# Second attention's scores from 32 rows of a head, two heads together, instead of block-diagonal keys

## The chip, the core and the metric

The program runs on one core of one Trainium2 chip. Time is device time of one execution in microseconds (us). A core has TensorE (PE), VectorE (DVE), ScalarE (ACT), GpSimd (POOL) and SyncE (SP), which issue their instructions in program order and wait for each other on semaphores. PE writes to eight banks of PSUM of 128 partitions x 512 f32.

## What is computed

The input x is 16 images of 16 x 16 tokens of 128 channels. Three stages follow each other, each added to its input: a windowed attention of 16 heads on the group-normed image ("first attention", windows of 64 tokens, with position bias and masks), an attention over the tokens, and a mixture of 8 experts. The change touches the second:

```python
b, n, c = x.shape                      # 16, 256, 128
qkv = x @ w_qkv + b_qkv                # x is layer-normed
qkv = qkv.reshape(b, n, 3, H, DH)      # H = 8 heads of DH = 16
q, k, v = [jnp.transpose(qkv[:, :, i], (0, 2, 1, 3)) for i in range(3)]
attn = jnp.einsum('bhqd,bhkd->bhqk', q, k) * scale
attn = jax.nn.softmax(attn, axis=-1)
out = jnp.einsum('bhqk,bhkd->bhqd', attn, v)
```

## The kernel before

All five engines run one software pipeline, written out by hand: `pipeline` calls `iteration` for i = -2 to 20, and each call works on eight images in different stages at once. X normalizes image i + 2, G projects keys, queries and values of image i + 1, **A** is first attention of image i, **M** the projections between the attentions of image i - 1, **Bm** second attention of image i - 2, **R** its output (i - 3), L and K the routing to experts (i - 4, i - 5). An iteration has eight steps, `for n in range(8)`, on every engine; second attention handles head n of its image in step n. The order in which the `if` blocks stand in a step is the order of the instructions on that engine. After the pipeline come 39 tiles of the experts and the output, which the change leaves alone.

The way of one head of second attention, with the lines of the profile:

1. PE, L1178: four matmuls make the 256 x 256 scores of head n in a bank, pSB for even heads, pSA for odd ones. Queries and keys are kept as a rounded high part and a low rest, both f32r. `q1` holds 64 rows of high parts and 64 of low ones for four heads; so that one head comes out, the keys `kbd1` are block-diagonal: each head has its own copy of 128 rows in which only its 2 x 16 rows are not zero.
2. DVE, L936: the maximum of each row (`mxb`). ACT, L694: exponentials into `pb`, in two halves, with sums. DVE, L828: reciprocal (`rcb`). POOL, L538: product.
3. PE, L1209, two steps later: transposes of `pb` into pTB. ACT, L708: copy of pTB to `ptb` (`tb_ev` counts it), at the end of the step. PE, L1225: product with the values into pOB, two heads at a time.

The block-diagonal keys are made by DMA: M writes its keys to `kst1` (ACT L636, DVE L927, step 6), and SP issues eight transfers an image (L433), a head each, to `kbd1`, which POOL has zeroed once (L505). PE waits for them before the image's first score (semaphores `k1_dma`, L1175). M's queries come in step 7: ACT L665 writes them rounded to all rows of `q1`, DVE L901 replaces the lower 64 rows by the rest.

First attention shares banks with it. At steps 0 and 4 PE makes the scores of two groups of heads (L1197, 64 small matmul pieces in tiles of 32 rows x 64 columns) in pSA and pTA; DVE adds bias and mask from there to `pa` (L951, two additions), takes the maximum (L973), and subtracts it (L979); ACT takes the exponential (L684); DVE sums (L991). ACT also copies keys and queries of G (L606, L611), values (L653) and the transposed `pta` (L714). An f32 matmul shows as two instructions in the profile, one on f32r as one.

What sets the order in step n of the kernel before, on PE: the score of head n; at steps 0 and 4 first attention's scores; key or query projection of G if n is odd; transposes of head n - 2; the projection if n is even; the values of two heads; then the small matmuls of the other stages. On DVE at step n: small work of the other stages; maximum of head n; at steps 0 and 4 the two additions; L973, reciprocal of head n, L979 at even n; L991, its reciprocal and that of head n at odd n. ACT's exponential of head n stands before its copy of pTB.

## Time and profile before

| | |
|---|---|
| median of three runs | 802.85 us (801.0 to 803.87) |
| profiled execution, its own time | 801.29 us |
| its span, first to last instruction | 799.5 us |
| mean granted clock of TensorE | 0.921 of 2.4 GHz |
| PE busy | 651.6 us (82%) |
| DVE busy | 546.9 us (68%) |
| ACT busy | 506.0 us (63%) |
| POOL busy | 472.8 us (59%) |
| DMA queue of SP | 22.8% of the 16 engines' span |

Busy time is that of an engine's instructions without overlaps. The pipeline with both attentions fills about 74 to 600 us of the span, the experts 635 to 760. Idle time stands before the instruction that ended it, with the one that released it ("issue" where the profile shows none).

### The profile page before, as it was taken

To read this page: it belongs to the slowest core of one execution; us is meant where nothing else is said; L and a number is where in the kernel's file an instruction comes from. 1 tells how busy PE (TensorE), PEld (TensorE's weight loads), DVE (VectorE), ACT (ScalarE), POOL (GpSimd) and SP (SyncE) were. 2 spreads that over 40 slices of the span, in tenths; PEclk is the share of its full clock that TensorE was granted. 3 is DMA by queue.
4 is the path that set the end of the run, shared out by engine and by line. 5 is a ranking of instruction groups with operands and counts; after the bars stand their busy time and mean duration, and the time that the engine had idled before them with its cause. 6 is when DMAs were issued, how large, how long until landed. Compare 5 with 4: busy or idle time off the path is not lost. (4 is left out here: it accounts for less than half of the span.)

```text
span 799.5 us, 19821 instructions
## 1 busy us (share of the span) xinstructions
PE 651.6 (82%) x6838; PEld 531.2 (66%) x6838; DVE 546.9 (68%) x1593; ACT 506.0 (63%) x1427; POOL 472.8 (59%) x524
## 2 busy tenths in 40 slices
PE   2787988989899998988999999887775099999910
PEld 2566776767777786766777777766553078888810
DVE  5666767768898887978788798995443245565622
ACT  3455877767778776768777788766551056666600
POOL 6354655555757767566676756756544416666645
PEclk9688999989999999999999999999896579999975
DMA  7002103030412303133140422403462113333248
GB/s 210 14 2 35 20 17 81 22 89 8 101 30 80 91 26 101 20 89 63 47 108 8 101 39 71 106 12 93 96 228 86 49 46 85 93 89 86 76 128 218
DMA packets 54218, 59.26 MB, mean 74 GB/s; under 512 B 10370, under 2 KB 49410, under 8 KB 53602
## 3 DMA queue, kind: packets, MB, share of 16 engines
q1 hardware_dynamic: 44918, 45.65, 22.8%
q0 software_dynamic: 4544, 9.38, 3.4%
q10 hardware_dynamic: 4656, 2.95, 1.3%
q8 instruction: 56, 0.92, 0.5%
q14 instruction: 44, 0.36, 0.2%
HBM read 36.00 MB, written 28.64 MB: 81 GB/s over the span
## 5 line engine op out<-in xcount | busy, mean ns | idle before, releaser
L538 POOL TENSOR_TENSOR pb<-pb,rcb 128x512 f32<-128x512 f32 x128 | 152.0, 1188 | 172.9 <-DVE rcb L828 172.5
L583 POOL DMA_INDIRECT ysl<-yo,dst x78 | 74.7, 957 | 62.1 <-DVE yo L1110 46.1
L694 ACT ACTIVATE pb<-pSB,mxb 128x256 f32<-128x256 f32 x128 | 59.6, 470 | 49.1 <-DVE mxb L936 48.5
L1209 PE MATMUL pTB<-ident,pb 128*128 128x128 f32 x512 | 80.9, 282 | 11.7 <-ACT ptb L708 9.1
L546 POOL TENSOR_TENSOR pa<-pa,rca 128x512 f32<-128x512 f32 x64 | 66.8, 1044 | 32.3 <-DVE rca L1001 32.3
L708 ACT ACTIVATE ptb<-pTB 128x512 f32<-128x512 f32 x128 | 77.4, 604 | 5.3 <-PE pTB L1209 4.3
L714 ACT ACTIVATE pta<-pTA 128x512 f32<-128x512 f32 x64 | 38.5, 602 | 64.5 <-PE pTA L1294 64.3
L694 ACT ACTIVATE pb<-pSA,mxb 128x256 f32<-128x256 f32 x128 | 59.9, 480 | 22.6 <-DVE mxb L936 22.4
L572 POOL DMA_INDIRECT slots<-rec,slot x64 | 63.1, 986 | 17.5 <-issue 16.8
L1225 PE MATMUL pOB<-ptb,v 128*32 128x256 f32 x512 | 72.9, 408 | 0.0
L1209 PEld LDWEIGHTS pTB<-ident,pb 128*128 128x128 f32 x512 | 58.7, 143 | 16.2 <-issue 11.2
L1178 PE MATMUL pSB<-kbd,q 128*128 128x256 f32 x256 | 45.5, 300 | 20.8 <-issue 19.7
L936 DVE TENSOR_REDUCE mxb<-pSB 128x2 f32<-128x512 f32 x64 | 43.7, 683 | 26.1 <-PE pSB L1178 25.9
L1084 DVE COPY xs<-pG 128x256 f32<-128x256 f32 x39 | 16.6, 425 | 58.3 <-PE pG L1363 58.3
L1178 PEld LDWEIGHTS pSB<-kbd,q 128*128 128x128 f32 x256 | 35.7, 191 | 29.2 <-issue 26.8
L979 DVE TENSOR_TENSOR pa<-pa,mxa 128x512 f32<-128x512 f32 x64 | 53.8, 840 | 0.3
L1137 PE MATMUL pG<-xnh,w0h 128*128 128x256 f32 x120 | 41.8, 348 | 12.2 <-ACT v L653 6.2
L1269 PE MATMUL pOA<-pta,v 128*64 128x64 f32 x1024 | 45.9, 234 | 7.2 <-ACT t2f L676 5.9
L936 DVE TENSOR_REDUCE mxb<-pSA 128x2 f32<-128x512 f32 x64 | 44.0, 688 | 10.1 <-PE pSA L1178 8.4
L991 DVE TENSOR_REDUCE sma<-pa 128x8 f32<-128x512 f32 x64 | 43.7, 683 | 10.1 <-ACT pa L684 9.3
L1269 PEld LDWEIGHTS pOA<-pta,v 128*64 128x64 f32 x1024 | 37.2, 143 | 18.4 <-issue 14.3
L1294 PE MATMUL pTA<-ident,pa 128*128 128x128 f32 x256 | 41.7, 288 | 8.8 <-POOL pa L546 6.9
(214 smaller groups left out, 1983.0 us busy)
## 6 DMA issues: line engine op xcount, KB each, us to landing
slots<-sel_dram SPq DMA_DIRECT2D x16, 1040.0 KB
kbd<-kst SPq DMA_DIRECT2D x128, 64.0 KB
xt<-slots SPq DMA_DIRECT2D x39, 130.0 KB, 2.2
...
```

The source lines that it names most:

```text
L538: pool.tensor_tensor(pb[:, b, :, :], pb[:, b, :, :], rcb[:, b, :].unsqueeze(2).to_broadcast([128, 2, TOK]), ALU.mult).then_inc(sb_nrm, 1)
L546: pool.tensor_tensor(pa[:, u, :, :], pa[:, u, :, :], rca[:, b, :].unsqueeze(2).to_broadcast([128, 8, WIN]), ALU.mult).then_inc(sa_nrm, 1)
L572: pool.indirect_dma_start(slots, bass.IndirectOffsetOnAxis(ap=slot[:, K.par, k, s:s + 1], axis=0), rec[:, K.par, s, k, :], None).then_inc( ...
L583: pool.indirect_dma_start(ysl, bass.IndirectOffsetOnAxis(ap=dst[:, t % YB, n:n + 1], axis=0), yo[:, t % YB, n, :], None).then_inc(y_dma[t ...
L694: last = a.activation(pb[:, b, qc, :], (pSB, pSA)[n % 2][:, qc * TOK:(qc + 1) * TOK], ACT.Exp, bias=mxb[:, b, qc:qc + 1], accum_out=smb[:, ...
L708: a.activation(ptb[:, k % 3, :, :], pTB[:, :].rearrange("p (a b) -> p a b", a=2), ACT.Copy).then_inc(tb_ev, 1)
L936: v.tensor_reduce(mxb[:, b1, :], bank[:, :].rearrange("p (a k) -> p a k", a=2), AX.X, ALU.max, negate=True).then_inc(sb_max, 1)
L979: v.tensor_tensor(pa[:, u, :, :], pa[:, u, :, :], mxa[:, b, :].unsqueeze(2).to_broadcast([128, 8, WIN]), ALU.subtract).then_inc(sa_sub, 1)
L1178: mm = pe.matmul((pSB, pSA)[n % 2][:, qc * TOK:(qc + 1) * TOK], q1[:, Bm.par, n // 4, qc * 128:(qc + 1) * 128], kbd1[Bm.par][:, part, n // ...
L1209: mm = pe.transpose(pTB[:, kc * TOK + qc * 128:kc * TOK + (qc + 1) * 128], pb[:, k % PBUFS, qc, kc * 128:(kc + 1) * 128], ident[:, :])
L1225: mm = pe.matmul(pOB[r:r + PAD1, g * TOK:(g + 1) * TOK], v1[:, J.par, kc, h * PAD1:(h + 1) * PAD1], ptb[:, h % 3, kc, :], start=(kc == 0), ...
L1269: mm = pe.matmul(pOA[WIN * jj:WIN * jj + WIN, w * WIN:(w + 1) * WIN], v0[:, J.par, w, jj, u, :, :].rearrange("p a d -> p (a d)"), pta[:, u ...
```

## The change

The columns of the projection are reordered, so that a head of second attention has 32 adjacent rows, 16 high and 16 low, both in `q1` and in the keys. Keys are now stored by image (`k1`, two parts), and a score is made of matmuls with 32 rows: `q1[r:r+32]` and `k1[r:r+32]`, r = 32 (h % 4). Block-diagonal keys, their transfers, their waits and the two memsets are gone. Heads n and n + 1 are made together at even n, piece by piece in turn, in pSB and pSA, behind the transposes and the even projection; the wait is for the exponentials of all heads below n. First attention's scores move from pSA to pTB, with pTA as before: they wait for ACT's copy of the last transposes out of pTB (of head 5 of the image before at step 0, of head 1 at step 4), and the transposes behind them wait for DVE's first addition. DVE makes its two additions ahead of the maximum. ACT writes the queries times `is_low` (1 on low rows, 0 on high ones), DVE then subtracts them on all 128 rows. In the setup the biases are loaded in 16 pieces instead of 2, and ACT reorders the weights.

```diff
-C0_DMAS, C1_DMAS, F_DMAS = (2 + NCH) * 16, 8 * 16, 16
+C0_DMAS, C1_DMAS, F_DMAS = (2 + NCH) * 16, 22 * 16, 16
...
+        is_low = sb("is_low", [128, 1])
+        bq1l = sb("bq1l", [C, 2])
...
+        w1p = sa_("w1p", [C, W1COLS])
...
         q1 = sa_("q1", [128, 2, 2, TOK], f32r)
-        kst1 = sa_("kst1", [128, 2, 2, TOK], f32r)
-        kbd1 = [sa_(f"kbd1_{p}", [128, 2, 2, 4, TOK], f32r) for p in range(2)]
+        k1 = sa_("k1", [128, 2, 2, 2, TOK], f32r)
...
             sp.dma_start(w1s, w1).then_inc(d_c1, 16)
-            sp.dma_start(bq1s[:, :], bq1).then_inc(d_c1, 16)
-            sp.dma_start(bk1s[:, :], bk1).then_inc(d_c1, 16)
+            for r in range(4):
+                for t in range(2):
+                    rows, of_head = slice(PAD1 * r + D1 * t, PAD1 * r + D1 * t + D1), slice(64 * t + D1 * r, 64 * t + D1 * r + D1)
+                    sp.dma_start(bq1s[rows, :], bq1[of_head, :]).then_inc(d_c1, 16)
+                    sp.dma_start(bk1s[rows, :], bk1[of_head, :]).then_inc(d_c1, 16)
             sp.dma_start(bv1s[:, :], bv1).then_inc(d_c1, 16)
             sp.dma_start(rws[:, :], rw).then_inc(d_c1, 16)
             sp.dma_start(rbs[:, :, :], rb.partition_broadcast(128)).then_inc(d_c1, 16)
...
-                if M is not None:
-
-
-                    wait(sp, m_klo, M.j + 1)
-                    if M.j < 2:
-                        sp.wait_ge(z_k1, M.j + 1)
-                    for h in range(8):
-                        rows = slice(D1 * h, D1 * h + D1)
-                        sp.dma_start(kbd1[M.par][rows, :, :, h % 4, :].bitcast(f32), kst1[rows, :, :, :].bitcast(f32))\
-                          .then_inc(k1_dma[M.par], 16)
...
-                if X is not None and X.j in (2, 3):
-                    pool.memset(kbd1[X.par][:, :, :, :, :].bitcast(f32), 0.0).then_inc(z_k1, 1)
...
                         a.wait_ge(m_k, M.j + 1)
 
-                        wait(a, k1_dma[(M.par + 1) % 2],
-                             (M.half + M.par) * 128 if M.j > 0 else 0)
+                        wait(a, sb_mm, (M.j - 1) * BU)
                         for g in range(2):
-                            last = a.activation(kst1[:, 0, g, :], pM[:, g * TOK:(g + 1) * TOK], ACT.Identity,
+                            last = a.activation(k1[:, M.par, 0, g, :], pM[:, g * TOK:(g + 1) * TOK], ACT.Identity,
                                                 bias=bk1s[:, g:g + 1])
                         last.then_inc(m_khi, 1)
...
                         a.wait_ge(m_q, M.j + 1)
                         if M.j == 0:
-                            a.wait_ge(c_bq, 1)
+                            a.wait_ge(z_low, 2)
                         wait(a, sb_mm, (M.j - 1) * BU)
                         for g in range(2):
                             last = a.activation(q1[:, M.par, g, :], pM[:, g * TOK:(g + 1) * TOK], ACT.Identity,
-                                                bias=bq1x[:, g:g + 1])
+                                                scale=is_low[:, 0:1], bias=bq1l[:, g:g + 1])
                         last.then_inc(m_qhi, 1)
...
                 if i == -1:
                     a.wait_ge(d_c1, C1_DMAS)
 
-                    a.activation(w1s[:, 0:QK1], w1s[:, 0:QK1], ACT.Copy, scale=SCALE1).then_inc(c_w1s, 1)
+                    for k in range(2):
+                        for t in range(2):
+                            a.activation(w1p[:, k * QK1:(k + 1) * QK1].rearrange("p (g r t d) -> p g r t d", g=2, t=2, d=D1)
+                                         [:, :, :, t, :],
+                                         w1s[:, k * QK1:(k + 1) * QK1].rearrange("p (g t r d) -> p g t r d", g=2, t=2, d=D1)
+                                         [:, :, t, :, :], ACT.Copy, scale=(SCALE1, 1.0)[k])
+                    a.activation(w1p[:, 2 * QK1:], w1s[:, 2 * QK1:], ACT.Copy).then_inc(c_w1s, 1)
                     a.wait_ge(c_w1s, 1)
-                    a.activation(w1h[:, :], w1s, ACT.Copy).then_inc(c_w1h, 1)
+                    a.activation(w1h[:, :], w1p[:, :], ACT.Copy).then_inc(c_w1h, 1)
                     a.activation(bq1x[:, :], bq1s[:, :], ACT.Copy, scale=SCALE1).then_inc(c_bq, 1)
...
                         v.wait_ge(m_qhi, M.j + 1)
                         for g in range(2):
-                            last = v.scalar_tensor_tensor(q1[64:, M.par, g, :], pM[64:, g * TOK:(g + 1) * TOK],
-                                                          bq1x[64:, g:g + 1], q1[64:, M.par, g, :].bitcast(f32),
+                            last = v.scalar_tensor_tensor(q1[:, M.par, g, :], pM[:, g * TOK:(g + 1) * TOK],
+                                                          bq1x[:, g:g + 1], q1[:, M.par, g, :].bitcast(f32),
                                                           ALU.add, ALU.subtract)
                         last.then_inc(m_qlo, 1)
...
                         v.wait_ge(m_khi, M.j + 1)
                         for g in range(2):
-                            last = v.scalar_tensor_tensor(kst1[:, 1, g, :], pM[:, g * TOK:(g + 1) * TOK],
-                                                          bk1s[:, g:g + 1], kst1[:, 0, g, :].bitcast(f32),
+                            last = v.scalar_tensor_tensor(k1[:, M.par, 1, g, :], pM[:, g * TOK:(g + 1) * TOK],
+                                                          bk1s[:, g:g + 1], k1[:, M.par, 0, g, :].bitcast(f32),
                                                           ALU.add, ALU.subtract)
                         last.then_inc(m_klo, 1)
...
+                    if A is not None and n % 4 == 0:
+
+                        if A.j == 0 and n == 0:
+                            v.wait_ge(c_bias, 1)
+                        for u, bank in ((n // 2, pTB), (n // 2 + 1, pTA)):
+                            v.wait_ge(sa_mm, A.j * AU + (u + 1))
+                            wait(v, ta_mm, (A.j - 1) * AU + (u + 1))
+                            v.tensor_tensor(pa[:, u, :, :].rearrange("p (r c) k -> p r c k", r=2),
+                                            bank[:, :].rearrange("p (r c k) -> p r c k", r=2, c=NCH),
+                                            bias0[:, :, :, :].rearrange("p r x y -> p r (x y)").unsqueeze(2)
+                                            .to_broadcast([128, 2, NCH, WIN]), ALU.add).then_inc(sa_add, 1)
                     if Bm is not None:
                         bank, b1 = (pSB, pSA)[n % 2], n % PBUFS
                         v.wait_ge(sb_mm, Bm.j * BU + (n + 1))
...
-                    if A is not None and n % 4 == 0:
-
-                        if A.j == 0 and n == 0:
-                            v.wait_ge(c_bias, 1)
-                        for u, bank in ((n // 2, pSA), (n // 2 + 1, pTA)):
...
                     v.wait_ge(c_w1h, 1)
-                    v.tensor_tensor(w1l[:, :], w1s, w1h[:, :].bitcast(f32), ALU.subtract).then_inc(c_w1l, 1)
+                    v.tensor_tensor(w1l[:, :], w1p[:, :], w1h[:, :].bitcast(f32), ALU.subtract).then_inc(c_w1l, 1)
                     group_variance(GN_PARTS[1], 2)
+                    v.wait_ge(d_c0, C0_DMAS)
+                    v.tensor_reduce(is_low[:, :], ident[:, :].rearrange("p (r t d) -> p t r d", t=2, d=D1)[:, 1, :, :],
+                                    AX.XY, ALU.add).then_inc(z_low, 1)
+                    v.wait_ge(z_low, 1)
+                    v.wait_ge(c_bq, 1)
+                    v.tensor_tensor(bq1l[:, :], bq1x[:, :], is_low[:, :].to_broadcast([C, 2]), ALU.mult).then_inc(z_low, 1)
...
                 for n in range(8):
-                    if Bm is not None:
-
-                        if n == 0:
-                            pe.wait_ge(m_qlo, Bm.j + 1)
-                            pe.wait_ge(k1_dma[Bm.par], Bm.half * 128 + 128)
-                        wait(pe, sb_exp, Bm.j * BU + (n - 1))
-                        if A is not None and n % 2 == 1:
-                            pe.wait_ge(sa_add, A.j * AU + (n // 2 + 1))
-                        for qc in range(2):
-                            for part in range(2):
-                                mm = pe.matmul((pSB, pSA)[n % 2][:, qc * TOK:(qc + 1) * TOK],
-                                               q1[:, Bm.par, n // 4, qc * 128:(qc + 1) * 128],
-                                               kbd1[Bm.par][:, part, n // 4, n % 4, :],
-                                               start=(part == 0), stop=(part == 1))
-                        mm.then_inc(sb_mm, 1)
                     if A is not None and n % 4 == 0:
 
                         u = n // 2
                         wait(pe, sa_add, A.j * AU + u)
                         wait(pe, ta_ev, A.j * AU + u - 1)
-                        if Bm is not None:
-                            wait(pe, sb_exp, Bm.j * BU + n)
+                        for J, k in steps_back(Bm, R, n - 1, 2) if n else (() if R is None else ((R, 5),)):
+                            wait(pe, tb_ev, J.j * BU + k + 1)
                         for pr in range(2):
                             for c in range(NCH):
-                                for r, bank in ((u, pSA), (u + 1, pTA)):
+                                for r, bank in ((u, pTB), (u + 1, pTA)):
...
                     for J, k in steps_back(Bm, R, n, 2):
                         wait(pe, sb_nrm, J.j * BU + (k + 1))
                         wait(pe, tb_ev, J.j * BU + k)
+                        if A is not None and n % 4 == 0:
+                            pe.wait_ge(sa_add, A.j * AU + n // 2 + 1)
...
@@ -1211,6 +1200,21 @@
                         mm.then_inc(tb_mm, 1)
                     if G is not None and n % 2 == 0:
                         keys_or_queries(n)
+                    if Bm is not None and n % 2 == 0:
+
+                        if n == 0:
+                            pe.wait_ge(m_qlo, Bm.j + 1)
+                        wait(pe, sb_exp, Bm.j * BU + n)
+                        for qc in range(2):
+                            for part in range(2):
+                                for h, bank in ((n, pSB), (n + 1, pSA)):
+                                    r, g = PAD1 * (h % 4), h // 4
+                                    mm = pe.matmul(bank[:, qc * TOK:(qc + 1) * TOK],
+                                                   q1[r:r + PAD1, Bm.par, g, qc * 128:(qc + 1) * 128],
+                                                   k1[r:r + PAD1, Bm.par, part, g, :],
+                                                   start=(part == 0), stop=(part == 1))
+                                    if qc == 1 and part == 1:
+                                        mm.then_inc(sb_mm, 1)
                     for J, k in head_pair(Bm, R, n):
                         wait(pe, tb_ev, J.j * BU + (k + 2))
```

How the instructions move, PE at the start of an image of second attention in the steady part, with the semaphores waited for (k, q are first attention's keys and queries, or second attention's in L1178 and L1212). Before:

```order
L1178 MATMUL pSB<-kbd_1,q 128x256 [waits sb_exp,k1_dma1,m_qlo]
L1178 MATMUL pSB<-kbd_1,q 128x256 x3
L1197 MATMUL pSA<-k,q 64x64 [waits ta_ev,sb_exp,sa_add,g_ev]
```

then 63 more pieces of L1197, and:

```order
L1209 MATMUL pTB<-ident,pb 128x128 [waits tb_ev,sb_nrm]
L1209 MATMUL pTB<-ident,pb 128x128 x3
L1137 MATMUL pG<-xnh,w0h 128x256 [waits g_ev,x_l]
L1138 MATMUL pG<-xnh,w0l 128x256
L1139 MATMUL pG<-xnl,w0h 128x256
L1225 MATMUL pOB<-ptb,v 32x256 [waits tb_ev]
```

Now, first attention's scores stand first, and in pTB:

```order
L1184 MATMUL pTB<-k,q 64x64 [waits ta_ev,tb_ev,sa_add,g_ev]
L1184 MATMUL pTB<-k,q 64x64
L1184 MATMUL pTA<-k,q 64x64 x2
```

and behind them:

```order
L1198 MATMUL pTB<-ident,pb 128x128 [waits sa_add,tb_ev,sb_nrm]
L1198 MATMUL pTB<-ident,pb 128x128 x3
L1139 MATMUL pG<-xnh,w0h 128x256 [waits g_ev,x_l]
L1140 MATMUL pG<-xnh,w0l 128x256
L1141 MATMUL pG<-xnl,w0h 128x256
L1212 MATMUL pSB<-k,q 128x256 [waits sb_exp,m_qlo]
L1212 MATMUL pSA<-k,q 128x256
```

The first score of second attention has moved behind first attention's scores, the transposes and the projection, and the transposes wait for `sa_add` too. At step 2, PE with heads 2 and 3 now has:

```order
L1198 MATMUL pTB<-ident,pb 128x128 [waits tb_ev,sb_nrm]
L1198 MATMUL pTB<-ident,pb 128x128 x3
L1139 MATMUL pG<-xnh,w0h 128x256 [waits g_ev]
L1140 MATMUL pG<-xnh,w0l 128x256
L1141 MATMUL pG<-xnl,w0h 128x256
L1212 MATMUL pSB<-k,q 128x256 [waits sb_exp]
```

where L1178 stood ahead of the transposes. On DVE at the start of an image, before:

```order
L936 TENSOR_REDUCE mxb<-pSB 128x2 [waits sb_mm]
L951 TENSOR_TENSOR pa<-pSA,bias 128x512 [waits ta_mm,sa_mm]
L951 TENSOR_TENSOR pa<-pTA,bias 128x512 [waits ta_mm,sa_mm]
L973 TENSOR_REDUCE mxa<-pa 128x8 [waits sa_add]
L828 RECIPROCAL rcb<-smb 128x2 [waits sb_nrm,sb_exp]
L979 TENSOR_TENSOR pa<-pa,mxa 128x512 [waits sa_max]
```

and now, with the maximum behind both additions:

```order
L936 TENSOR_TENSOR pa<-pTB,bias 128x512 [waits ta_mm,sa_mm]
L936 TENSOR_TENSOR pa<-pTA,bias 128x512 [waits ta_mm,sa_mm]
L943 TENSOR_REDUCE mxb<-pSB 128x2 [waits sb_mm]
L969 TENSOR_REDUCE mxa<-pa 128x8 [waits sa_add]
L824 RECIPROCAL rcb<-smb 128x2 [waits sb_nrm,sb_exp]
L975 TENSOR_TENSOR pa<-pa,mxa 128x512 [waits sa_max]
```

## Rows read from the trace of the kernel before

**Rows 1.** Busy time by stretch: from, to, length, busy of each engine, clock.

```profile
103.00:545.30 442.30, 403.86 (x5002) 328.82 (x5002) 367.19 (x995) 331.97 (x1008) 286.96 (x317) 0.98 0.25 61
```

**Rows 2.** Timeline of PE: start, us, line, op, [idle before <-releaser]; second and fifteenth image.

```profile
103.05 0.71 PE L1178 MATMUL pSB<-kbd,q 128*128 128x256 f32 x4 [1.35 <-issue]
...
545.34 0.71 PE L1178 MATMUL pSB<-kbd,q 128*128 128x256 f32 x4 [0.50 <-issue]
```

**Rows 3.** Groups of instructions: busy, mean ns | idle before, by releaser.

```profile
L1178 PE MATMUL pSB<-kbd,q 128*128 128x256 f32 x256 | 45.5, 300 | 20.8 <-issue 19.7 <-DMA kbd<-kst 1.1
L936 DVE TENSOR_REDUCE mxb<-pSB 128x2 f32<-128x512 f32 x64 | 43.7, 683 | 26.1 <-PE pSB L1178 25.9
```

**Rows 4.** Timeline of PE in the image that starts at 380.08.

```profile
380.08 0.71 PE L1178 MATMUL pSB<-kbd,q 128*128 128x256 f32 x4 [2.21 <-issue]
380.72 0.27 PE L1197 MATMUL pSA<-k,q 32*64 32x64 f32 x2
...
381.81 0.66 PE L1209 MATMUL pTB<-ident,pb 128*128 128x128 f32 x4
...
382.76 1.06 PE L1225 MATMUL pOB<-ptb,v 128*32 128x256 f32 x8
...
386.90 0.37 PE L1348 MATMUL pM<-ahead,ones 128*128 128x16 f32 x2
387.12 0.72 PE L1178 MATMUL pSB<-kbd,q 128*128 128x256 f32 x4
387.68 0.60 PE L1209 MATMUL pTB<-ident,pb 128*128 128x128 f32 x4
```

**Rows 5.** Timeline of DVE in the same image.

```profile
380.83 0.69 DVE L936 TENSOR_REDUCE mxb<-pSB 128x2 f32<-128x512 f32 x1 [2.44 <-PE pSB L1178]
381.91 0.69 DVE L951 TENSOR_TENSOR pa<-pSA,bias 128x512 f32<-128x512 f32 x1 [0.40 <-PE pTA L1197]
...
388.08 0.68 DVE L936 TENSOR_REDUCE mxb<-pSB 128x2 f32<-128x512 f32 x1
...
396.81 0.69 DVE L951 TENSOR_TENSOR pa<-pSA,bias 128x512 f32<-128x512 f32 x1 [0.40 <-PE pTA L1197]
...
399.45 0.69 DVE L979 TENSOR_TENSOR pa<-pa,mxa 128x512 f32<-128x512 f32 x1
...
407.20 0.60 DVE L966 TENSOR_SCALAR tn<-t,mv,rs 128x128 f32<-128x128 f32 x2 [0.73 <-POOL rs L523]
```

**Rows 6.** Timeline of ACT: the end of the image before, and the same image.

```profile
377.81 0.59 ACT L708 ACTIVATE ptb<-pTB 128x512 f32<-128x512 f32 x1
...
381.55 0.47 ACT L694 ACTIVATE pb<-pSB,mxb 128x256 f32<-128x256 f32 x1 [0.98 <-DVE mxb L936]
...
382.38 0.20 ACT L694 ACTIVATION_READ_ACCUMULATOR pb<-pSB,mxb 128x1 f32 x1
382.87 0.38 ACT L606 ACTIVATE k<-pG 128x256 f32<-128x256 f32 x1 [0.29 <-PE pG L1139]
...
384.44 0.60 ACT L714 ACTIVATE pta<-pTA 128x512 f32<-128x512 f32 x1 [0.70 <-PE pTA L1294]
...
386.62 0.61 ACT L708 ACTIVATE ptb<-pTB 128x512 f32<-128x512 f32 x1
...
395.28 0.63 ACT L708 ACTIVATE ptb<-pTB 128x512 f32<-128x512 f32 x1
...
412.73 0.59 ACT L708 ACTIVATE ptb<-pTB 128x512 f32<-128x512 f32 x1
```

**Rows 7.** Setup: SP's queue, the landing of its last load, ACT.

```profile
17.60 0.43 SPq L405 DMA_DIRECT2D rbs<-rb_dram  x1
18.08 0.44 SPq L406 DMA_DIRECT2D iota<-iota_dram  x1
...
rbs<-rb_dram SPq DMA_DIRECT2D x1, 8.0 KB, 4.6
...
22.72 0.41 ACT L720 ACTIVATE q<-q 128x256 f32<-128x256 f32 x1
```

9 lines of the change are left out of this document (1 added, 8 removed).

## The prediction

> **What bounds the kernel now.** I read the busy times of a long stretch first, then the groups of instructions with what ended their idle time, then one image in order of time. The stretch from the second image's first score of second attention to the fifteenth's [rows 1, 2] holds 13 images in 545.34 - 103.05 = 442.3 us, so 34.0 us an image. TensorE (PE) is busy for 403.9 us of it, 91%, VectorE (DVE) for 367.2, 83%, ACT for 332.0 and POOL for 287.0. That looks like PE's kernel. The groups say something else as well [rows 3]: PE itself stands 20.8 us before the pSB scores, once an image, for the block-diagonal keys (19.7 us of it bears no name, 1.1 us is named as the transfer), and DVE's maxima over pSB wait 25.9 us for PE. So there are two candidates, PE's length and the relay score, maximum (DVE), exponential (ACT), reciprocal (DVE), product (POOL), transpose (PE), copy of pTB (ACT).
>
> The timeline of the image that starts at 380.08 decides between them. I count from the end of ACT's copy of head 5 out of pTB, 377.81 + 0.59 = 378.40, because the new order hangs on it; the same event an image later ends at 412.73 + 0.59 = 413.32 [rows 6], 34.92 us on. (This image waited 2.21 us for its keys [rows 4], about 0.9 more than the mean, which is why it is longer than 34.0.) On this scale the first maximum stands at 2.43, the additions of first attention's bias at 3.51, head 2's maximum at 9.68, the step-4 additions at 18.41 and the subtraction after them at 21.05 [rows 5]. From there to the end of the image, 13.87 us, DVE waits once, 0.73 us for POOL [rows 5], and never for PE. There the image is DVE's, and whatever makes DVE late at step 4 stays.
>
> **The matmuls.** A head's four score pieces now take 387.68 - 387.12 = 0.56 us [rows 4]: about 0.12 us each and 0.08 for the turn from f32 to f32r. The change issues as many pieces, 32 an image, each from 32 of the 128 rows, two heads in turn. From below: if two pieces run side by side, a pair costs 4 x 0.12 and some 0.1 for the switch of tiling (before first attention's scores the same four pieces take 0.64 instead of 0.56 [rows 4]), 0.6 us against 1.12. From above: two 128x16 matmuls with 128x128 weights start 0.11 us apart (386.90 to 387.12), so it is the load of 128 columns of weights, not the 16 moved, that sets their pace; if loads for different rows of the array queue likewise, a pair costs 8 x 0.11 + 0.1 = 1.0 us. I take the lower value, by the row nearest in kind: first attention's scores use two row groups and two column groups, and 64 pieces go from 380.72 to 381.81, 0.017 us each. The Trainium skill, "TensorE: Matmul & The Clock Gate", section "LDWEIGHTS (loading the stationary operand)", speaks against me: a 32x128 load takes as long as a 128x128 one, since columns count. By it alone the pair would cost 1.0 us; its page "TensorEngine Tiling (Array Packing)", "Key Properties", lets different tiles load and multiply in parallel, which would give 0.6. So PE loses 4 x 0.5 = 2 us of work an image, less 0.2 since the odd keys now follow f32 work: about 1.8 us, 29 us over 16 images.
>
> **The transfers.** 128 DMAs, SP's queue time for them and two memsets on POOL go. What goes from the path is PE's wait, 20.8 / 16 = 1.3 us an image, if nothing else is late. Next late is the copy of head 5 out of pTB, at my zero: PE may now start first attention's scores only then, since they go to pTB.
>
> **The order, which I cost on DVE.** (a) Start of an image. PE starts first attention's scores at 0.05; DVE may add 381.91 - 380.72 = 1.19 later, at 1.27. The transposes into pTB wait for that addition (0.69 and 0.08 to hand over), at 2.04; transposes and key projection take 382.76 - 381.81 = 0.95; from a score's start to its maximum are 380.83 - 380.08 = 0.75, for a pair at half the pace too. First maximum: 3.74, where it was 2.43. DVE has done its additions by 2.6 and waits 1.2. (b) Steps 1 and 2. The first exponential follows 0.72 after its maximum (4.46). From it to the copy of head 7 ACT takes 386.62 - 381.55 = 5.07, of which 0.29 and 0.70 were waits for PE that are now past; so the copy starts at 8.54 and ends at 9.14. Before, head 2's scores stood ahead of the transposes that need this copy; now they stand behind them. 9.14 + 0.05 + 0.95 + 0.75 = 10.9 for head 2's maximum, against 9.68. (c) To step 4. From head 2's maximum to the end of the copy of head 1 were 395.28 + 0.63 - 388.08 = 7.83; ACT waited in it for PE, and I take 7.4. First attention's scores need that copy too (their bank is pTB): addition at 10.9 + 7.4 + 0.05 + 1.19 = 19.5. (d) Head 4's maximum follows at 19.5 + 2.47 = 22.0 by the steps of (a); its exponential is done 0.72 + 1.03 later (1.03 from 381.55 to the end of the last read, 382.58), 23.8; DVE's reciprocal stands ahead of the subtraction, which so comes at 23.9 instead of 21.05. (e) The rest stays 13.87: the image takes 37.7 us. Against the mean of 34.0 that is 3.7; against this image, whose wait for its keys is gone in the walk, 2.8. The 0.73 us at POOL may be partly eaten, and both ends of 7.4 are open by 0.4, so I take **3.3 us an image**. It holds in the 14 images of second attention that run beside first attention, half of it in the first two, where the later stages do not run yet: 12 x 3.3 + 2 x 1.65 = 43 us.
>
> **The setup.** The two bias loads become sixteen: 14 more on SP at 18.08 - 17.60 = 0.48 us, so the last load that ACT waits for is issued at 17.60 + 6.7 = 24.3 and lands 4.6 later, 28.9 [rows 7]. ACT came to it at 22.72 without waiting. Five reordering copies stand for one of 0.41: some 1.0 more. DVE stands behind ACT's w1h with first attention's first addition, and has two small operations more. I take **+7 us**; nothing if the thin first iterations swallow it, 8 at most.
>
> **Hidden or small.** q's low half on 128 rows instead of 64 has the same length per row: 0. The memsets: POOL is idle around them: 0. The last two images have no first attention beside them; there a pair must wait for both exponentials of the pair before, but PE's cut helps: 0, between -3 and +6.
>
> **Sum.** The profiled execution took 801.29 us (span 799.5), 1.6 below the median of 802.85. 801.3 + 43 + 7 = **851 us**. PE's 29 us do not enter: they become idle time.
>
> **Rivals.** 1. *PE is the bound and the relay has slack* (the other side): DVE and ACT catch up within the image, so that the DMA wait and PE's cut both count. 801.3 - 20.8 - 29 + 7 = 758; half of it 782. For it: 91% busy. Against it: DVE's row of work from 399.45 without a wait for PE. It decides if head 2's maximum comes before 9.7 and step 4's addition before 18.4 on my scale; chance 0.11. 2. *Only the start and step 4 are lost*, the copies of heads 7 and 1 come early enough: about 1.5 us an image, 801.3 + 20 + 7 = 828; chance 0.16. 3. *Row groups do not load side by side*: 0.4 to 0.5 us more at heads 0, 2 and 4, where DVE waits for the pair, 14 x 1.4 = 20: 871. This is where the first of the two pages above would lead. Against it the 0.017 us; chance 0.08. 4. *The clock*: the stretch was granted 0.98 [rows 1]; if some 3 us more of each image ran at 1.2 instead of 2.4 GHz because PE stands more, that is about 1 us of the relay, 14 x 1 = 14, so 865; chance 0.06. 5. *Everything cancels*: 800 to 805, 0.03. The forecast (838 to 862) has 0.56.
>
> **Numbers.** A change of 0.3%, 2.4 us, is about what a measurement of this kernel can tell from none. Slower: 0.56 + 0.16 + 0.08 + 0.06 = 0.86; same 0.03; faster 0.11. The range runs from 815, below rival 2, to 870: it leaves out rival 1, rival 5 and most of rival 3, about 0.2.
>
> **What would show it.** Second attention's first score starting some 36 to 38 us apart; no wait of PE without a name before the scores, but waits of its transposes into pTB for DVE's addition, of first attention's scores for the copy of pTB, and DVE waiting for pSB about 1.2 us at heads 0, 2 and 4; score pieces about 0.06 us apart; PE's busy time some 29 us less; ACT's reordering copies near 29 us. I am wrong if an image takes 34 us or less with the copies of heads 7 and 1 done before PE asks for them.

## The result and the profile after

The changed kernel takes **897.11 us** (median of 10 runs, 892.88 to 901.57), the kernel before beside it 802.8 us: 1.121 times as long (95% interval 1.116 to 1.126). The profiled execution took 897.15 us, 95.9 more than the one of before. Forecast were 851 us and a range of 815 to 870: the sign is right, and about half of the loss was not foreseen.

Its page, in the same views as before: busy time of each engine, forty slices of the span, and the queue that carried the keys:

```profile
span 895.3 us, 19653 instructions
...
PE 699.0 (78%) x6838; PEld 548.8 (61%) x6838; DVE 534.8 (60%) x1595; ACT 506.4 (57%) x1431; POOL 464.3 (52%) x522
...
PE   3688878888888888888888888988767529999930
...
PEclk9587898998888978887898789898995558999985
...
q1 hardware_dynamic: 34902, 37.26, 13.3%
```

PE has gaps in every slice of the images' part, and the granted clock, 0.98 on average in it before [rows 1], now drops again and again. The transfers are gone (the queue fell from 22.8% of the engines' time to 13.3%). The groups, with idle time before them and what ended it:

```profile
L684 ACT ACTIVATE pb<-pSB,mxb 128x256 f32<-128x256 f32 x128 | 59.6, 470 | 172.6 <-DVE mxb L943 172.6
L1198 PE MATMUL pTB<-ident,pb 128*128 128x128 f32 x512 | 90.8, 306 | 47.6 <-DVE pa L936 25.0
...
L943 DVE TENSOR_REDUCE mxb<-pSB 128x2 f32<-128x512 f32 x64 | 44.2, 691 | 80.0 <-PE pSB L1212 55.5
...
L1212 PE MATMUL pSB<-k,q 32*128 32x256 f32 x256 | 59.8, 364 | 0.0
...
L1184 PE MATMUL pTB<-k,q 32*64 32x64 f32 x1024 | 39.9, 230 | 19.1 <-ACT ptb L698 19.1
...
L936 DVE TENSOR_TENSOR pa<-pTB,bias 128x512 f32<-128x512 f32 x32 | 22.1, 691 | 50.9 <-PE pTA L1184 50.9
```

Every wait that the prediction listed is there: the transposes for DVE's addition (25.0 us), first attention's scores for the copy of pTB (19.1), DVE for the scores of even heads (80.0, where it was 26.1 [rows 3]). PE's wait for its keys is gone.

Where the 95.9 us lie is told by the first score of second attention in the first, the sixteenth and two later images (timeline of PE; start, duration, line):

```profile
77.95 0.38 PE L1212 MATMUL pSB<-k,q 32*128 32x256 f32 x1
...
439.20 0.58 PE L1212 MATMUL pSB<-k,q 32*128 32x256 f32 x1
439.21 0.57 PE L1212 MATMUL pSA<-k,q 32*128 32x256 f32 x1
439.58 0.41 PE L1212 MATMUL pSB<-k,q 32*128 32x256 f32 x1
...
478.35 0.57 PE L1212 MATMUL pSB<-k,q 32*128 32x256 f32 x1
...
664.72 0.38 PE L1212 MATMUL pSB<-k,q 32*128 32x256 f32 x1
```

In the kernel before the first image's score starts at 73.9 and the sixteenth's at 576.5. So 4.0 us come before the first score, (664.7 - 77.9) - (576.5 - 73.9) = 84.2 us in the fifteen periods between, and the rest, 7.6, behind. Over the thirteen inner periods the mean is 39.9 us against 34.0.

Two heads' pieces do start together (439.20 and 439.21, 439.58 for the next two): row groups load and multiply side by side (at 439.20 the two loads start together too). But these pieces take twice the time that they take at 2.4 GHz, since this stretch has the lower clock. Busy time and granted clock of consecutive stretches of the same image (engines with busy time and count; PEclk 1.00 is 2.4 GHz, 0.50 is 1.2 GHz):

```profile
430.00:437.40 7.40, 4.99 (x103) 4.12 (x101) 5.41 (x15) 6.81 (x19) 5.75 (x6) 1.00 0.09 29
437.40:444.20 6.80, 6.65 (x33) 4.94 (x34) 3.30 (x8) 2.63 (x8) 4.83 (x8) 0.50 0.03 10
444.20:457.80 13.60, 11.00 (x165) 8.96 (x163) 9.53 (x32) 9.47 (x30) 7.05 (x8) 1.00 0.01 3
457.80:461.20 3.40, 3.40 (x21) 2.06 (x19) 1.36 (x5) 0.61 (x3) 0.00 (x0) 0.51 0.00 0
461.20:471.00 9.80, 9.07 (x87) 7.45 (x84) 9.50 (x27) 7.53 (x25) 6.07 (x7) 1.00 0.38 134
```

PE was busy for 4.99 of 7.40 us, then it ran at 1.2 GHz for 6.8 us, and again for 3.4 us after the gaps around 455. At the lower clock it is busy nearly all the time (6.65 of 6.80 us), and DVE (3.30) and ACT (2.63) stand for more than half of it: the slow stretch lies on the relay, at the very step whose scores are late. All such stretches between the first and the sixteenth image's first score add up to 163.8 us, 20.5 in the kernel before.

DVE and ACT in that image, as in [rows 5, 6]:

```profile
434.55 0.59 ACT L698 ACTIVATE ptb<-pTB 128x512 f32<-128x512 f32 x1
...
436.71 0.69 DVE L936 TENSOR_TENSOR pa<-pTB,bias 128x512 f32<-128x512 f32 x1 [1.57 <-PE pTA L1184]
...
440.46 0.69 DVE L943 TENSOR_REDUCE mxb<-pSB 128x2 f32<-128x512 f32 x1 [2.46 <-PE pSB L1212]
...
441.19 0.47 ACT L684 ACTIVATE pb<-pSB,mxb 128x256 f32<-128x256 f32 x1 [3.87 <-DVE mxb L943]
...
447.98 0.69 DVE L943 TENSOR_REDUCE mxb<-pSB 128x2 f32<-128x512 f32 x1 [0.90 <-PE pSB L1212]
...
456.53 0.69 DVE L936 TENSOR_TENSOR pa<-pTB,bias 128x512 f32<-128x512 f32 x1 [1.48 <-PE pTA L1184]
...
461.73 0.67 DVE L975 TENSOR_TENSOR pa<-pa,mxa 128x512 f32<-128x512 f32 x1
...
474.44 0.59 ACT L698 ACTIVATE ptb<-pTB 128x512 f32<-128x512 f32 x1
```

The chain can be followed from engine to engine: addition, transposes, scores, maximum, exponential, each engine's wait naming the one ahead of it.

### The profile page after: what moved, and what is told of

It reads as the page before. It is cut to its first block and busy times, and to the rows that moved or that the text cites. A ratio compares the mean times of both kernels' runs of the same rounds, so it can differ in the third digit from the quotient of the medians.

```text
span 895.3 us, 19653 instructions
## 1 busy us (share of the span) xinstructions
PE 699.0 (78%) x6838; PEld 548.8 (61%) x6838; DVE 534.8 (60%) x1595; ACT 506.4 (57%) x1431; POOL 464.3 (52%) x522
## 3 DMA queue, kind: packets, MB, share of 16 engines
q1 hardware_dynamic: 34902, 37.26, 13.3%
## 5 line engine op out<-in xcount | busy, mean ns | idle before, releaser
L1198 PE MATMUL pTB<-ident,pb 128*128 128x128 f32 x512 | 90.8, 306 | 47.6 <-DVE pa L936 25.0
L1198 PEld LDWEIGHTS pTB<-ident,pb 128*128 128x128 f32 x512 | 64.3, 156 | 58.6 <-issue 51.8
L1229 PE MATMUL pOB<-ptb,v 128*32 128x256 f32 x512 | 92.9, 499 | 0.0
L704 ACT ACTIVATE pta<-pTA 128x512 f32<-128x512 f32 x64 | 38.6, 603 | 49.3 <-PE pTA L1298 49.2
L1139 PE MATMUL pG<-xnh,w0h 128*128 128x256 f32 x120 | 50.8, 424 | 12.5 <-POOL xnl L551 5.7
L1212 PE MATMUL pSB<-k,q 32*128 32x256 f32 x256 | 59.8, 364 | 0.0
L1212 PE MATMUL pSA<-k,q 32*128 32x256 f32 x256 | 59.7, 364 | 0.0
L1184 PEld LDWEIGHTS pTB<-k,q 32*64 32x64 f32 x1024 | 36.0, 143 | 32.1 <-issue 32.1
L1184 PE MATMUL pTB<-k,q 32*64 32x64 f32 x1024 | 39.9, 230 | 19.1 <-ACT ptb L698 19.1
L1298 PE MATMUL pTA<-ident,pa 128*128 128x128 f32 x256 | 48.4, 321 | 7.4 <-POOL pa L537 6.3
L936 DVE TENSOR_TENSOR pa<-pTB,bias 128x512 f32<-128x512 f32 x32 | 22.1, 691 | 50.9 <-PE pTA L1184 50.9
```

The lines of the kernel that those rows point to most:

```text
L1184: mm = pe.matmul(bank[WIN * w:WIN * w + WIN, (pr * NCH + c) * WIN:(pr * NCH + c + 1) * WIN], q0[D0 * r:D0 * r + D0, A.par, c, t:t + WIN], ...
L1198: mm = pe.transpose(pTB[:, kc * TOK + qc * 128:kc * TOK + (qc + 1) * 128], pb[:, k % PBUFS, qc, kc * 128:(kc + 1) * 128], ident[:, :])
L1212: mm = pe.matmul(bank[:, qc * TOK:(qc + 1) * TOK], q1[r:r + PAD1, Bm.par, g, qc * 128:(qc + 1) * 128], k1[r:r + PAD1, Bm.par, part, g, :], ...
L1229: mm = pe.matmul(pOB[r:r + PAD1, g * TOK:(g + 1) * TOK], v1[:, J.par, kc, h * PAD1:(h + 1) * PAD1], ptb[:, h % 3, kc, :], start=(kc == 0), ...
```

## The experiments

My theory (A) was that the order on PE and DVE costs it, not the new form of the scores; and that PE's new gaps bring the low clock, which costs as much again. Rivals: the small pieces of 32 rows, or the setup. The four kernels of the first group share one chip; the kernel before took 799.2 us there, and 798.6 to 800.4 us beside the later ones. Each ratio is to the kernel before on the same chip.

**The new keys, the order of before.** 32-row keys without block-diagonal copies or transfers, the changed setup, but one head a step ahead of first attention's scores, these in pSA and pTA, DVE's additions behind its maximum.

```diff
+                    if Bm is not None:
+                        wait(pe, sb_exp, Bm.j * BU + (n - 1))
+                        r, g = PAD1 * (n % 4), n // 4
...
+                                mm = pe.matmul((pSB, pSA)[n % 2][:, qc * TOK:(qc + 1) * TOK],
+                                               q1[r:r + PAD1, Bm.par, g, qc * 128:(qc + 1) * 128],
+                                               k1[r:r + PAD1, Bm.par, part, g, :],
...
-                                for r, bank in ((u, pTB), (u + 1, pTA)):
+                                for r, bank in ((u, pSA), (u + 1, pTA)):
```

> The changed data layout (a head's 32 rows, no block-diagonal keys, no transfers, the new setup) in the order and the banks of before: one head a step, first attention's scores in pSA and pTA, DVE's additions behind the maximum. Theory A, the order and the shared bank pTB cost the time: an image falls back to 33 to 34 us, the nameless wait before the first score of an image goes, the whole is 780 to 800 us, at or below before, with the clock of before (0.92). Rival B, the 32-row pieces cost the time, by their tiling or by letting the clock fall: it stays over 850 us, with long stretches at 1.2 GHz.

802.0 us, 1.003 times before (0.998 to 1.007); 33.68 us an image, as theory A had it, though 2 us above its range for the whole. All of the loss is gone. So is the expected gain, of which more below.

**The old keys, the new order.** The kernel before with its block-diagonal keys and transfers, and the pairs, banks and waits of the change.

```diff
+                    if Bm is not None and n % 2 == 0:
+                        wait(pe, sb_exp, Bm.j * BU + n)
...
+                                for h, bank in ((n, pSB), (n + 1, pSA)):
...
+                                                   kbd1[Bm.par][:, part, g, h % 4, :],
```

> The kernel before (block-diagonal keys, their transfers, 128-row pieces, the old setup) with the new order and banks: pairs at even steps behind transposes and projection, first attention's scores in pTB and pTA, DVE's additions first. Theory A (order): as slow as the change or a little slower, 890 to 915 us, since a pair costs PE 1.1 us instead of 0.6. Rival B (32-row pieces): 800 to 850 us. Rival C, both about equally: 850 to 885.

886.9 us, 1.112 (1.101 to 1.122), 39.6 us an image, with 95.8 us at 1.2 GHz between the first and the sixteenth image's first score. The order alone costs the loss, low clock included, but for what the intervals of the two ratios leave open. These two runs leave nothing of the 12% for the 32-row pieces; what those cost on a smaller scale comes further down.

**The clock.** The changed kernel, with useless 128x256 pieces for PE where it would stand: eight ahead of first attention's scores, six ahead of the transposes that wait for the addition, all into pSB (the eight wait until its last scores have been read). They add work and take none away.

```diff
+                            for k in range(8):
+                                pe.matmul(pSB[:, 0:TOK], w0h[:, 0:128], w0h[:, 0:TOK], start=True, stop=True)
                         wait(pe, sa_add, A.j * AU + u)
...
+                                for f in range(6):
+                                    pe.matmul(pSB[:, 0:TOK], w0h[:, 0:128], w0h[:, 0:TOK], start=True, stop=True)
                             pe.wait_ge(sa_add, A.j * AU + n // 2 + 1)
```

> The changed kernel with useless matmuls where PE stands at steps 0 and 4: 8 pieces of 128x256 f32r into the free bank pSB before first attention's scores (about 0.95 us), 6 more behind them before the transposes (0.7 us); the scores overwrite them. If the drops of TensorE's clock to 1.2 GHz cost some 3 us an image on top of the relay, and come from PE standing: the clock stays up, an image takes 37 to 39 us, the whole 860 to 880. If the clock costs nothing (the relay alone makes 40 us an image) or does not depend on PE standing: 897 to 915 us.

860.7 us, 1.074 (1.066 to 1.082): with more work it is 36 us faster than the change. Ten of its thirteen inner images have no stretch at 1.2 GHz at all, the sum of such stretches falls from 163.8 to 28.8 us, and the mean period from 39.9 to 37.3 us. The long stretch of its trace (115 to 630 us), with PE busy for 88%:

```profile
115.00:630.00 515.00, 451.79 (x5456) 364.42 (x5454) 370.50 (x1056) 346.92 (x1060) 299.97 (x334) 0.98 0.13 46
```

The tenth image of it, at the full clock, to be held against the walk of the prediction (timelines of ACT and DVE):

```profile
414.08 0.59 ACT L698 ACTIVATE ptb<-pTB 128x512 f32<-128x512 f32 x1
...
416.44 0.69 DVE L936 TENSOR_TENSOR pa<-pTB,bias 128x512 f32<-128x512 f32 x1 [1.77 <-PE pTA L1188]
...
418.90 0.69 DVE L943 TENSOR_REDUCE mxb<-pSB 128x2 f32<-128x512 f32 x1 [1.17 <-PE pSA L1219]
...
425.92 0.69 DVE L943 TENSOR_REDUCE mxb<-pSB 128x2 f32<-128x512 f32 x1 [0.90 <-PE pSB L1219]
...
434.53 0.69 DVE L936 TENSOR_TENSOR pa<-pTB,bias 128x512 f32<-128x512 f32 x1 [1.54 <-PE pTA L1188]
...
438.85 0.67 DVE L975 TENSOR_TENSOR pa<-pa,mxa 128x512 f32<-128x512 f32 x1
...
451.41 0.60 ACT L698 ACTIVATE ptb<-pTB 128x512 f32<-128x512 f32 x1
```

The fillers are not quite free: in this image the eight run from 414.17 to 415.29 and first attention's scores start at 415.22, 0.55 us behind the copy of pTB, where in the change they start 0.15 behind it (435.29). So the 37.3 us hold up to 0.4 us of the fillers' own.

**The setup.** The change with the sixteen bias loads issued last, on a semaphore of their own that ACT awaits one iteration later.

```diff
             sp.dma_start(iota[:, :], iota_d).then_inc(d_f, 16)
+            for r in range(4):
...
+                    sp.dma_start(bq1s[rows, :], bq1[of_head, :]).then_inc(d_bq, 16)
...
+                if i == 0:
+                    a.wait_ge(d_bq, 16 * 16)
```

> The changed kernel with the sixteen small bias loads issued last, on a semaphore of their own that ACT waits for one iteration later; likewise the two small operations of DVE. If the setup costs what the first score's later start shows (77.9 against 73.9 us) the whole falls by about 4 us, to 891 to 895; if the delay is swallowed later, no change.

893.7 us (1.109 to 1.126), first score at 73.6 instead of 77.9 us. 4.3 us are gained at the start; the 3.4 us between the medians lie within the intervals.

**Place and bank apart.** In the second group the pair goes to the head of the even step with first attention's scores still in pTB and the maximum ahead of the additions again; or it stays late, with first attention's scores back in pSA and no wait of the transposes for the additions (the pair, whose second bank pSA is, waits for them instead).

```diff
                 for n in range(8):
+                    if Bm is not None and n % 2 == 0:
+                        wait(pe, sb_exp, Bm.j * BU + n)
...
                     if A is not None and n % 4 == 0:
```

> As the change (pairs of 32-row scores, pTB for first attention's scores), but the pair stands at the head of the even step, ahead of first attention's scores and the transposes, and VectorE takes its maximum before the additions, as before. Theory A (the place of the pair in the step is what costs, since the maximum of heads 0, 2, 4, 6 comes late): the relay of maximum, exponential and sum starts on time, what stays is TensorE's wait for the additions at steps 0 and 4 (about 1 us each) against 2 us of TensorE work saved by pairs running side by side: 32.5 to 35 us an image, 785 to 820 us. Theory B (the shared bank pTB costs: ptb copy, scores, additions, transposes become one chain): the chain at steps 0 and 4 gets longer still, since the additions now stand behind the maximum, 37 us an image or more with TensorE at 1.2 GHz again in part, 850 to 900 us.

818.0 us, 1.024 (1.018 to 1.030), 34.8 us an image: most of the loss hangs on the place (with it the order of DVE's maximum and additions, which moved along and was not tried alone). Its DVE waits 17.0 us for even heads' scores instead of 80.0.

```diff
-                                for r, bank in ((u, pTB), (u + 1, pTA)):
+                                for r, bank in ((u, pSA), (u + 1, pTA)):
...
-                        if A is not None and n % 4 == 0:
-                            pe.wait_ge(sa_add, A.j * AU + n // 2 + 1)
                         for kc in range(2):
...
                         wait(pe, sb_exp, Bm.j * BU + n)
+                        if A is not None and n % 4 == 0:
+                            pe.wait_ge(sa_add, A.j * AU + n // 2 + 1)
```

> As the change, with the pair where the change has it, but first attention's scores go into pSA and pTA again, the transposes don't wait for the additions, and the pair waits for them instead (for pSA). Theory A (place of the pair): the maxima of heads 0, 2, 4, 6 stay late by transposes, projection and the wait for the additions: 36 to 39 us an image, 840 to 880 us. Theory B (shared bank): TensorE no longer stands at the transposes behind the additions, it does not fall to 1.2 GHz, and the period goes back to 33.5 to 35 us, 800 to 825 us. Should TensorE's granted clock stay at 2.4 GHz with the period at 37, the clock hangs on the wait at the transposes and the relay on the place.

847.2 us, 1.064 (1.058 to 1.070), 36.1 us an image. Its group of maxima still waits for the pair:

```profile
L943 DVE TENSOR_REDUCE mxb<-pSB 128x2 f32<-128x512 f32 x64 | 44.2, 691 | 68.6 <-PE pSA L1212 41.3
```

Both kernels still lose clock: 44.4 us (early pair) and 46.1 us (bank given back) at 1.2 GHz in the fifteen periods, against 13.7 in the first experiment. Their parts are therefore read from images without such a stretch, from the copy of head 5 out of pTB to the same copy an image later; first the early pair, then the late pair without the shared bank:

```profile
352.00:386.00 34.00, 29.69 (x394) 23.51 (x392) 28.36 (x79) 26.27 (x80) 23.28 (x27) 1.00 0.14 50
...
437.90:473.84 35.94, 30.24 (x401) 23.56 (x396) 28.19 (x79) 25.93 (x80) 23.11 (x27) 1.00 0.13 46
```

Most of the first experiment's inner images take 33.9 us on this scale, most of the filler run's 37.3. So at the full clock the shared bank with an early pair costs 0.1 us an image, the late place without the shared bank 2.1, and both together 3.4, up to 0.4 of it the fillers'. They do not simply add up: about 1 us comes only when the late pair stands behind transposes that wait for the addition. From there to the 39.9 us of the change it is another 2.6 us, the clock's.

**The pairs early, and the late loads.**

```diff
+                if i == 0:
+                    a.wait_ge(d_bq, 16 * 16)
...
+                    if Bm is not None and n % 2 == 0:
...
                     if A is not None and n % 4 == 0:
```

> e6_early with the 16 bias loads issued last. By the run of the change with that edit (first score 73.6 in place of 77.9 us) this takes up to 4 us off e6_early, less where the images' own periods lengthen. By theory A 781 to 816 us, by theory B 846 to 896 us.

810.5 us, 1.018 (1.012 to 1.024), first score at 70.6 us.

**Where did the expected gain go?** The first experiment has no transfers and no wait for them, 1.3 us an image by [rows 3], and gained at most 0.3 us an image on the profile. Single images tell more than the mean. With all stages running and at the full clock, those images of the kernel before in which PE stood only 0.41 to 0.66 us ahead of the first score took 32.9 to 33.1 us; the one of [rows 4], with 2.21 us, took 34.9. The first experiment's take 33.8 to 33.9, but for one of 33.6. An image of each, from copy to copy of head 5, before and first experiment:

```profile
413.32:446.39 33.07, 31.01 (x388) 25.21 (x388) 28.19 (x79) 25.86 (x80) 23.29 (x27) 1.00 0.24 62
...
377.96:411.81 33.85, 33.13 (x390) 25.70 (x390) 27.90 (x80) 26.14 (x81) 23.23 (x27) 1.00 0.13 49
```

So the long waits for the keys did go from the path, and an image became 0.8 us longer than an undisturbed one of before. The second and third image, beside which no routing runs yet, did not: 32.9 and 33.2 us, 33.0 and 33.4 before. PE is busy for 2.1 us more: a single head's four pieces keep it 0.66 us until its next matmul, where the 128-row pieces took 0.56 (medians at 2.4 GHz). I tried the kernel with the late loads:

```diff
+                if i == 0:
+                    a.wait_ge(d_bq, 16 * 16)
```

> The 32-row keys with the order and banks of before, one head a step, and the 16 bias loads issued last and awaited one iteration later. The kernel with this order (e1_single) took 802.0 us with the first score at 76.5 us and 33.7 us an image, TensorE busy 97% of these images. Taking the loads off the start brought the first score of the changed kernel from 77.9 to 73.6 us. If these two are independent: first score near 73, 33.7 an image, 798 us (794 to 801), ratio 0.998. If the images' period is what absorbs the start (TensorE fully busy from the first image), the same. Rival: the loads come back as a delay of image 0's queries, first score 76 and 802 us.

800.0 us, 1.001 (0.998 to 1.005). The long stretch of the first experiment's trace (103 to 540 us):

```profile
103.00:540.00 437.00, 424.55 (x5003) 328.98 (x5004) 353.85 (x992) 335.57 (x1011) 285.41 (x314) 1.00 0.13 47
```

PE is busy for 97% of it. That looked like the answer, so I took PE's work away: heads 2 and 3, 6 and 7 go side by side at the head of steps 2 and 6, where pSA is free; the others stay alone.

```diff
-                    if Bm is not None:
+                    if Bm is not None and n % 4 < 2:
...
+                    if Bm is not None and n % 4 == 2:
+                        wait(pe, sb_exp, Bm.j * BU + n)
...
+                                for h, bank in ((n, pSB), (n + 1, pSA)):
```

> The order and banks of before with 32-row keys (e1_single: 33.7 us an image, TensorE busy 97%), but heads 2 and 3, and 6 and 7, go side by side at the head of steps 2 and 6, where first attention has no scores in pSA; heads 0, 1, 4, 5 stay one a step. Theory A (with the transfers gone TensorE's own work bounds the image, which is why their removal alone gained nothing): two pairs take about 0.8 us in place of two times 0.7, 1.1 to 1.2 us less TensorE work an image, 32.5 to 32.8 us an image, 780 to 788 us, ratio 0.978 to 0.988. Rival: TensorE now waits at step 2 for the exponential of head 1 (pSA) and gives the gain back there, or VectorE's relay is as long as TensorE's work: 33.5 to 34 an image, 798 to 806 us.

809.5 us, 1.015 (1.008 to 1.021), above both forecasts. The same stretch:

```profile
103.00:540.00 437.00, 403.28 (x4986) 314.84 (x4985) 352.51 (x984) 334.97 (x1011) 283.79 (x312) 1.00 0.13 45
```

PE's busy time fell by 21 us, and an image still took 33.7 us. A busy share of 97% had not meant that PE was the bound. What came instead was more gaps: in the first and last of the fifteen periods PE ran at 1.2 GHz for 10.2 us each (6.8 and 3.4 in the first experiment), and the last took 33.4 us instead of 29.1.

With the late loads it is 803.1 us (1.004 to 1.011), not the 777 to 785 expected; its last period has 20.5 us at 1.2 GHz:

```diff
+                if i == 0:
+                    a.wait_ge(d_bq, 16 * 16)
...
+                    if Bm is not None and n % 4 == 2:
```

> e9_hybrid with the 16 bias loads issued last and awaited one iteration later. First score at 71 us in place of 76.5 (as in e5_single_setup, which gave only 2 of these 5 us to its time, 800.0 against 802.0 us). 2 to 5 us under e9_hybrid: 777 to 785 us; if the start is absorbed, the same as e9_hybrid.

**A wait of DVE.** The routing's reciprocal, for which DVE waits 0.8 us at the head of step 1, goes behind that step's work; once in the kernel with single heads and once in the one with two pairs.

```diff
-                    if K is not None and n == 1:
-                        v.wait_ge(q_den, K.j + 1)
-                        v.wait_ge(r_two, K.j + 1)
-                        v.reciprocal(rec[:, K.par, :, 0, C:C + 1], rden[:, :, :]).then_inc(q_fin, 1)
...
                     if Bm is not None and n % 2 == 1:
                         reciprocal_b(n)
+                    if K is not None and n == 1:
...
```

> e5_single_setup (800.0 us, 33.8 us an image, TensorE nearly full) with one small VectorE instruction moved: the routing's reciprocal, which waits 0.8 us for GpSimd's copies at the head of step 1, goes behind that step's maximum, sum and reciprocal. No TensorE work changes. Theory V (VectorE's chain of maxima, which waits there, sets the period; this is why e9_hybrid's 1 us less TensorE work an image left it at 33.7): 32.9 to 33.3 us an image, 788 to 794 us. Theory P (TensorE's own 32.7 us of work an image is the bound after all, and e9_hybrid lost its gain to a wait of its own): 33.6 to 33.9, 798 to 802 us. Between the two (33.2 to 33.6) both are bounds at once, and e12_hybrid_late_rec must come out lower than this.

> e10_hybrid_setup (803.1 us) with the same instruction moved, so that VectorE's chain and TensorE's work are both shorter. Theory V alone: as much less an image as e11_late_rec, 32.9 to 33.3 us, 790 to 797 us. If both are bounds at once: 32.3 to 32.8 us an image, 782 to 790 us. If a third thing bounds (the relay through the exponential and the sum): 33.7 us an image again, 800 to 804 us.

798.1 us (0.997 to 1.002) and 806.3 us (1.006 to 1.012), 33.8 and 33.7 us an image. Theory V fails. The first run is what theory P forecast, but the run with two pairs had already taken PE's work without effect; the second has the period of the third case, and for the whole 2 us more. In the first of them, DVE's wait did not go but moved to the maximum behind it, by name to PE:

```profile
414.58 0.69 DVE L931 TENSOR_REDUCE mxb<-pSA 128x2 f32<-128x512 f32 x1 [0.84 <-PE pSA L1184]
```

**GpSimd's writes.** Followed back from wait to wait, the second of these traces leads through POOL's four indirect writes of routed rows, 5 us between the products of heads 6 and 7. I moved them to steps 2 and 3 of the next iteration, where POOL stood for 4.2 us.

```diff
-                    if n == 6 and K is not None:
+                    if n in (2, 3) and N is not None:
+                        for s in (n - 2,):
...
                                     rec[:, N.par, s, k, :], None).then_inc(slot_dma[N.par], 16)
...
+                held[0] = K if K is not None and K.j < B - 1 else None
```

> e11_late_rec (798.1 us, 33.8 us an image) with GpSimd's four indirect writes of an image's routed rows moved from behind the normalisation of head 6 to behind those of heads 2 and 3 of the next image, two each, where GpSimd stands idle for 4.2 us. Theory G (the writes hold back the normalisations of head 7 and of first attention's last scores, for which TensorE waits 1.1 us an image): TensorE's work of 32.7 us an image (97% of 33.7) is then the bound, 32.8 to 33.2 us an image, 783 to 792 us. If TensorE's work was the bound already: 33.6 to 33.9, 796 to 800 us. If the writes hurt at their new place (the relay of heads 2 and 3): over 34.

> e12_hybrid_late_rec (806.3 us, 33.7 us an image, TensorE's work 31.1 us) with the same writes moved. Theory G with TensorE freed too: 32.0 to 32.7 us an image, 780 to 792 us, below e13_slots by the period though TensorE may run at 1.2 GHz in more places at the end. If another chain holds the image: 33.5 to 33.9, 803 to 808 us.

842.6 us (1.051 to 1.063) and 833.0 us (1.033 to 1.047), 37.3 and 36.9 us an image: for the first the outcome named last, harm at the new place; the second is outside all that was expected. Until the routing starts, the first of the two has the periods that the kernels with the old place have (33.0, 33.2, 33.7 us); the fifth to the fourteenth take 36.8 to 39.9. The gap was no slack. POOL at the new place:

```profile
451.13 1.04 POOL L546 TENSOR_TENSOR pa<-pa,rca 128x512 f32<-128x512 f32 x1
452.33 1.01 POOL L578 DMA_INDIRECT slots<-rec,slot  x1 [0.16 <-issue]
453.64 0.96 POOL L578 DMA_INDIRECT slots<-rec,slot  x1 [0.30 <-issue]
454.62 0.74 POOL L511 TENSOR_TENSOR rs<-rs,half 128x2 f32<-128x2 f32 x1
```

The two writes stand ahead of L511, a small power that DVE needs for the layer norm of M, and DVE's wait for it went from 1.5 us in all to 28.6:

```profile
L969 DVE TENSOR_SCALAR tn<-t,mv,rs 128x128 f32<-128x128 f32 x32 | 9.9, 351 | 28.6 <-POOL rs L511 28.6
```

And the writes at their old place can't have held the image by much either: the fourth period, in which none has run yet at the new place, takes 33.7 us, and the periods that have them at the old one 33.9. Three things have been taken from the image of 33.7 us: 21 us of PE's work, a wait of DVE, and the writes from their place; none shortened it. Which chain does hold it, and why it is 0.8 us longer than an undisturbed image of before, **stays open**; PE's longer score pieces are the obvious candidate, but the run with two pairs speaks against them. No version tried is faster than the kernel before by more than the measurement tells; the best, single heads with the late loads and the moved reciprocal, is 0.999 times its time (0.997 to 1.002).

## Why the prediction was right and where it failed

**Right: the mechanism.** The walk through an image, on its own scale from the end of the copy of head 5, against the tenth image of the filler run (full clock, 414.08 + 0.59 as zero) and of the change (434.55 + 0.59):

| event | before | forecast | filler run | the change |
|---|---|---|---|---|
| step-0 addition | 3.51 | 1.27 | 1.77 | 1.57 |
| first maximum | 2.43 | 3.74 | 4.23 | 5.32 |
| head 2's maximum | 9.68 | 10.9 | 11.25 | 12.84 |
| step-4 addition | 18.41 | 19.5 | 19.86 | 21.39 |
| subtraction | 21.05 | 23.9 | 24.18 | 26.59 |
| rest of the image | 13.87 | 13.87 | 13.16 | 13.30 |
| image | 34.92 | 37.7 | 37.3 | 39.9 |

At the full clock each stretch from one event of the walk to the next, (a) to (d), holds to 0.15 us. Two ends do not: the first addition is 0.5 late, most of it the fillers' own, and the rest of the image, taken as fixed, is 0.7 shorter. The term of 3.3 us an image is the 37.3 - 34.0 of the filler run, and that it fits to the tenth is luck: it was chosen between 2.8 and 3.7, and the two errors nearly cancel. Over fifteen periods it has (631.2 - 79.4) - 502.6 = 49.2 us, where I had 43. Two sums of the prediction are off by the last digit, 37.7 us for 37.8 and 782 for 783, and change nothing.

**Right: the pieces.** Two heads start 0.01 us or less apart and the next two, once the first are out, 0.12 later at 2.4 GHz. At this clock a pair keeps PE 0.66 us until its next matmul (0.6 forecast, 1.0 by rival 3), and a pair of 128-row pieces 1.04 in the second experiment. The side-by-side loading that the Trainium skill states ("TensorEngine Tiling (Array Packing)", "Key Properties") is what the trace shows. The rule of the Trainium skill that a load of 32 rows takes as long as one of 128 ("TensorE: Matmul & The Clock Gate", "LDWEIGHTS (loading the stationary operand)") agrees with the single loads, 190 and 191 ns on average in the first experiment and 191 and 193 before; it does not set the pace of a pair, since loads for different row groups overlap. Rival 3 falls.

**Wrong: the clock.** This is the step that failed. The prediction let PE's 29 us "become idle time" at no cost, and put the clock into a rival of its own, 3 us an image at 1.2 GHz and 1 us of loss, with a chance of 0.06. The trace has 8.4 to 18.9 us an image in twelve of the fifteen periods, 163.8 us in all, and the filler run prices it at 39.9 - 37.3 = 2.6 us an image, or somewhat more, since the fillers cost a little themselves: over the fifteen periods (the filler run's first and sixteenth score stand at 79.4 and 631.2 us, which leaves 49.2 us above before) 84.2 - 49.2 = **35.0 us**. It was not an alternative to the late relay but its consequence: whoever forecasts that PE will stand for 0.9 us, from the end of first attention's scores (0.05 + 1.09 in the walk) to the transposes at 2.04, must ask in the same breath what clock the next matmuls get. PE's busy time, forecast to fall by 29 us, rose from 652 to 699 for that reason.

**Wrong in size: setup and end.** Setup +7 became +4.0 at the first score. The last load was issued at 23.7 us as forecast (24.3), but landed 2.8 us later and not 4.6, so ACT's reordering copies start at 26.5 instead of near 29; the rounded weights are 4.6 us later than before. Nor are the 4.0 us the setup's alone: the new order with the old setup has its first score at 75.7 us, the new setup with the old order at 76.5, where before has 73.9. The two images behind first attention, at 0 between -3 and +6, cost with all that follows 7.6; 105.1 us at 1.2 GHz behind the sixteenth first score, against 81.1 before, are part of it, how large a part wasn't tried. Together: 4.0 + 49.2 + 35.0 + 7.6 = 95.8 us, the difference of the two spans.

**Wrong, and hidden by the rest: the DMA wait.** It was to give 1.3 us an image. It vanished, but with the order of before the mean image went from 34.0 to 33.7 only. Images of before with 0.41 to 0.66 us of it took 33.1 us or less, the one with 2.21 took 34.9, so the long waits were on the path. But with the new keys, one head a step, the images beside which the routing runs take 33.9. The prediction had nothing that lengthens an image in that way, and its cause is open.
